# Perceiver weights loaded in an earlier stage, output sums summed in place, expert weights cut in halved chunks

### What is the reference?

```
xn = layernorm(x); ln = layernorm(latents)        # x here is the context, latents are the 512 rows
q = ln @ Wq                                       # 512 -> 1024, 16 heads of 64
k, v = split(concat(xn, ln) @ Wkv)                # 589 keys
attn = softmax(where(mask, q k^T / 8, -max))
out = layernorm((attn @ v) @ Wout)                # the read-out
x = x + out
y = layernorm(x); e = argmax(x @ Wg.T)            # one of 8 experts per row
x = x + gelu((y * s_e + b_e) @ W1_e + b1_e) @ W2_e + b2_e
```

### What was edited?

- The slots stage loads the raw parts of Wq and Wkv once its gate products are done, cuts them between its own steps on ScalarE and VectorE, and copies Wout to a scratch in memory. Some of its tiles (SnT, qT, kT, AT, y) now lie in the room of WhhT. Wq and Wkv stay in SBUF until the program's end.
- The latents stage has no separate raw tile of its output: it lies in the tile of the low part, so ScalarE waits for the store of two batches ago before it writes the raw values and not after.
- The perceiver starts without weight blocks. V has its high and low columns swapped for odd heads, so that the two halves of the output are added in place in O; the low part of O is cut on GpSimd. The wait for the store of O moves from the VectorE sum to the ScalarE cut of the high part.
- After the last key and value products, SyncE loads Wout and batch 0's output into the room of Wq and Wkv; Wout is cut in the perceiver's last four steps.
- In the experts stage a chunk has one expert, there are sixteen chunks, two per batch, and the raw chunk has two buffers. A chunk is loaded when the one two before it is cut, in the queue ahead of the next batch's loads.

```diff
 def build_slots(...)
+            sp.wait_ge(*pe_s.at(0, "gi", C - 1, 2))
+            for n, (name, t, h) in enumerate(parts):
+                if n >= 3:
+                    sp.wait_ge(cut_lo, 2 * (n - 2))
+                sp.dma_start(stage(n), rows(a["L1_xattn_" + name])[:, :, h * D:(h + 1) * D]).then_inc(part_in[n % 3], 16)
+            sp.dma_start(Wout_s, a["L1_xattn_Wout"]).then_inc(copied, 16)
...
+            def kept_hi(n):
+                part, raw, hi, _ = kept[n]
+                act.wait_ge(part_in[part % 3], 16 * (part // 3 + 1))
+                act.activation(hi, raw, ACT.Copy).then_inc(cut_hi, 1)
...
+            def kept_lo(n):
+                _, raw, hi, lo = kept[n]
+                dve.wait_ge(cut_hi, n + 1)
+                dve.tensor_tensor(lo, raw, f32(hi), ALU.subtract).then_inc(cut_lo, 1)
...
                 copy(("v", j), v[:, j, :])
+                for n in ((0,), (1,), (2, 3), (4, 5))[j]:
+                    kept_lo(n)
 def build_latents(...)
-        full = two("full", [P, C, Z])
+        full = [f32(z[:, :, :]) for z in z_lo]
...
-                    act.wait_ge(*dve_s.before(i, "lo", m, C - 1))
+                    act.wait_ge(z_out[m], i * 32 + 32)
 def build_perceiver(...)
-            w_sync(sp, 0, 2)
             load(0)
-            w_sync(sp, 2)
             sp.wait_ge(mask_row, 2)
...
+            def ahead():
+                sp.wait_ge(*pe_s.after("K", PAIRS - 1, 1))
+                sp.wait_ge(*pe_s.after(*v_unit(QUADS - 1, NC - 1)))
+                sp.dma_start(f32(Wout[1]), Wout_s.rearrange("(k p) n -> p k n", p=P)).then_inc(wout_in, 16)
+                for b in range(AHEAD):
+                    for n in range(2):
+                        sp.dma_start(f32(o_next[n][:, b * BP:(b + 1) * BP, :]), o_s[n][b:b + 1].rearrange("b k p t -> p (b k) t")).then_inc(o_ahead, 16)
...
+            def low_part(p):
+                pool.wait_ge(*act_s.after("O hi", p))
+                pool.tensor_tensor(Os[1][:, :], O[:, :], f32(Os[0][:, :]), ALU.subtract).then_inc(*pool_s.mark("O lo", p))
...
+                if t == 2 and g >= 3 and g % 2 == 1:
+                    low_part((g - 3) // 2)
+            low_part(PAIRS - 1)
...
-                    copy(low[:, :], Oc[HD:P, :], "low", g - 2)
+                    x, p = g % 2, (g - 2) // 2
+                    if x == 0 and p > 0:
+                        act.wait_ge(*pool_s.after("O lo", p - 1))
+                    copy(O[x * HD:(x + 1) * HD, :], Oc[(1 - x) * HD:(2 - x) * HD, :], "low", g - 2)
...
+                        if p > 0:
+                            act.wait_ge(o_out, 32 * p)
...
+                if STEPS <= n < STEPS + 4:
+                    act.wait_ge(wout_in, 16)
+                    act.activation(wout_part(0, n - STEPS), f32(wout_part(1, n - STEPS)), ACT.Copy).then_inc(*act_s.mark("hi", "Wout", n - STEPS))
...
-                    if x == 0 and p > 0:
-                        dve.wait_ge(o_out, 32 * p)
-                    dve.tensor_tensor(O[x * HD:(x + 1) * HD, :], Oc[0:HD, :], low[:, :], ALU.add).then_inc(*dve_s.mark("O", g))
+                    r = slice(x * HD, (x + 1) * HD)
+                    dve.tensor_tensor(O[r, :], Oc[r, :], O[r, :], ALU.add).then_inc(*dve_s.mark("O", g))
 def build_experts(...)
-    NCH = 8
+    NCH = 2 * B
...
-        raw = g_both[:, 0:CW]
+        raws = [g_both[:, n * CW:(n + 1) * CW] for n in range(2)]
...
-                if n > 0:
-                    sp.wait_ge(*dve_s.after("chunk lo", n - 1))
+                if n >= 2:
+                    sp.wait_ge(*dve_s.after("chunk lo", n - 2))
...
-            w_sync(sp, 0, 1)
-            load_o(0, 0, K // 2)
-            w_sync(sp, 1, 2)
-            load_o(0, K // 2, K)
             load_x(0)
+            load_chunk(0)
+            load_chunk(1)
             for b in range(B):
                 if batch(b + 1):
                     load_o(b + 1)
                     load_x(b + 1)
-                load_chunk(b)
-                store_chunk(b)
+                for n in (2 * b, 2 * b + 1):
+                    store_chunk(n)
+                    if n + 2 < NCH:
+                        load_chunk(n + 2)
...
                 if now:
-                    shifts(b)
+                    shifts(2 * b)
+                    shifts(2 * b + 1)
                     read_out(b, 3)
```

More of the change, by code:

```diff
@@ L944, in _, with build_slots @@
                     w_vector(dve, 3, NW)
-def build_slots(nc, orders, a, si_s, vo_s):
+def build_slots(nc, orders, a, si_s, vo_s, Wq, Wkv, Wout_s):
     B = si_s.shape[0]
@@ L975, in build_slots @@
         gate = [sb(f"gate{n}", [P, BS]) for n in range(3)]
-        SnT = sb("SnT", [P, C, BS])
-        qT, kT = sb("qT", [P, BS]), sb("kT", [P, BS])
+        SnT = WhhT[:, :, 0:BS]
+        qT, kT = WhhT[:, 0, 2 * D:2 * D + BS], WhhT[:, 1, 2 * D:2 * D + BS]
         v = si
         A = sb("A", [P, NP, P])
-        AT = sb("AT", [P, NP, P])
+        AT = WhhT[:, 2, 2 * D:2 * D + NP * P].rearrange("p (j k) -> p j k", k=P)
         amx, asum = sb("amx", [P, NP]), sb("asum", [P, NP])
-        y = sb("y", [P, NP, D])
+        y = WhhT[:, 0:NP, D:2 * D]
         stats, mv = sb("stats", [P, NP, 6]), sb("mv", [P, NP, 2])
@@ L1019, in build_slots @@
             dve_s.alias(("read", "gh", n), ("gh", n, C - 1))
+        parts = [("Wq", Wq, 0), ("Wq", Wq, 1)] + [("Wkv", Wkv, h) for h in range(4)]
+        part_in, cut_hi, cut_lo = [sem(f"part{n}_in") for n in range(3)], sem("cut_hi"), sem("cut_lo")
+        copied = sem("copied")
+        stage = lambda n: WihT[:, :, n % 3 * D:(n % 3 + 1) * D]
+        kept = [(n, stage(n)[:, c:c + 2, :], t[0][:, c:c + 2, h * D:(h + 1) * D], t[1][:, c:c + 2, h * D:(h + 1) * D])
+                for n, (_, t, h) in enumerate(parts) for c in range(0, C, 2)]
         block = ctx.enter_context(nc.Block())
@@ L1043, in _ @@
             sp.wait_ge(out, 16 * NP)
+            sp.wait_ge(copied, 16)
         @block.gpsimd
@@ L1145, in _ @@
                         act.activation(gate[n][:, :], gate[n][:, :], func).then_inc(*act_s.mark(name, c))
+            for n in range(6):
+                kept_hi(n)
             for j in range(NP):
@@ L1151, in _ @@
                                    accum_out=asum[s, j:j + 1]).then_inc(*act_s.mark("A", j, b))
+                kept_hi(6 + j)
+            for n in range(6 + NP, len(kept)):
+                kept_hi(n)
         @block.vector
@@ L1217, in _ @@
                 copy(("AT", j), AT[:, j, :])
+                kept_lo(6 + j)
                 dve.wait_ge(*pe_s.at(0, "y", j))
@@ L1333, in _ @@
             for m in range(2):
-                pool.memset(full[m][:, :, :], 0.0).then_inc(setup, 1)
+                pool.memset(full[m], 0.0).then_inc(setup, 1)
             def invert(i, m):
@@ L1475, in _, with read_out_tiles, build_perceiver @@
                            .then_inc(*dve_s.mark("lo", m, c))
-def build_perceiver(nc, orders, a, z_s, o_s, xs_s, mask_s):
+def read_out_tiles(Wq, Wkv, T):
+    flat = lambda t: t[:, :, :].rearrange("p c n -> p (c n)")
+    return ([flat(t).rearrange("p (k d) -> p k d", d=512) for t in Wq],
+            [flat(t).rearrange("p (k t) -> p k t", t=T) for t in Wkv])
+def build_perceiver(nc, orders, a, z_s, o_s, xs_s, mask_s, Wq, Wkv, Wout_s):
     B = z_s[0].shape[0]
@@ L1522, in build_perceiver @@
         PTh, PTl = (sb(n, [P, RING, T], F32R) for n in ("PTh", "PTl"))
-        low = sb("low", [HD, T])
+        O = sb("O_sum", [P, T])
         Os = pair("O", [P, T])
-        O = f32(Os[1][:, :])
         least, rs = (sb(n, [P, 2, NT]) for n in ("least", "rs"))
@@ L1536, in build_perceiver @@
         z_in, o_out, blank = sem("z_in"), sem("o_out"), sem("blank")
+        wout_in, o_ahead = sem("wout_in"), sem("o_ahead")
+        AHEAD = 1
+        Wout, o_next = read_out_tiles(Wq, Wkv, T)
+        wout_part = lambda n, k: Wout[n][:, 2 * k:2 * k + 2, :]
         dup = [sem(f"dup{m}") for m in range(2)]
         pe_s, act_s, dve_s, pool_s = (Marks(sem(n), orders) for n in ("products", "act", "dve", "pool"))
[L1540 to L1545, removed]
         flat = [t[:, :, :].rearrange("p t k -> p (t k)") for t in Pr]
-        slots = [t[:, 0:2048] for t in flat]
         mrow = [t[0:1, 2048:2048 + B // 2 * SKP].rearrange("o (b s) -> o b s", s=SKP) for t in flat]
-        w_sync, w_scalar, w_vector, w_cut = load_and_split(st, weights, "w", slots)
         q_of = lambda n: (n - 1) // LEAD + 1 if n % LEAD == 1 and (n - 1) // LEAD + 1 < PAIRS else None
@@ L1583, in values @@
             src = bank_of[u][0:n, 0:J * QH * HD].rearrange("p (j h d) -> p j h d", j=J, d=HD)
-            to = V[q % 2][0:n, j:j + J, :, :]
-            return src, to[:, :, :, 0:HD], to[:, :, :, HD:P]
+            src = src.rearrange("p j (h r) d -> p (j h) r d", r=2)
+            to = V[q % 2][0:n, j:j + J, :, :].rearrange("p j (h r) (x d) -> p (j h) (r x) d", r=2, d=HD)
+            return src, to[:, :, 0:4:3, :], to[:, :, 1:3, :]
         block = ctx.enter_context(nc.Block())
```

(65 more changed lines are left out.)

30 lines of the change are left out of this document (9 added, 21 removed).

### Where does the old version spend its time?

One profiled execution on the slowest core, in us unless ns is written; L12 is line 12 of the kernel. 1 busy time (PEld: TensorE's weight loads), 2 busy tenths in 40 slices (PEclk: granted clock), 3 DMA queues, 4 the chain that ended last, 5 costly groups with the idle time before them and its releaser, 6 DMA issues. The chain is left out here.

```text
span 3114.8 us, 43373 instructions
## 1 busy us (share of the span) xinstructions
PE 2756.6 (88%) x15650; PEld 2323.5 (75%) x15650; DVE 2101.4 (67%) x4249; ACT 1575.4 (51%) x3064; POOL 1466.0 (47%) x1087
## 2 busy tenths in 40 slices
PE   6788889986868499999999999999999998689687
PEld 5677777765434389898898988989889897577476
DVE  4766666661338577777777877777777777457655
ACT  2333333321104467676776767767677676101175
POOL 2454444331001155555555555556555565356555
PEclk9899999996975699999999999999999999789899
DMA  5111111114018732323223232233322311857474
GB/s 180 50 49 53 53 53 53 39 35 169 1 50 323 282 70 69 97 70 111 66 69 97 76 105 66 69 100 79 99 68 67 97 51 44 290 203 242 176 263 169
DMA packets 184000, 335.11 MB, mean 108 GB/s; under 512 B 52008, under 2 KB 58155, under 8 KB 176749
## 3 DMA queue, kind: packets, MB, share of 16 engines
q1 hardware_dynamic: 161553, 257.30, 27.9%
q0 software_dynamic: 11680, 45.02, 3.9%
q10 hardware_dynamic: 10560, 30.08, 2.5%
HBM read 164.30 MB, written 146.61 MB: 100 GB/s over the span
## 5 line engine op out<-in xcount | busy, mean ns | idle before, releaser
L1671 POOL TENSOR_SCALAR pa_Pr<-pa_Pr,pa_rs 128x590 f32<-128x590 f32 x512 | 904.1, 1770 | 671.9 <-DVE pa_rs L1898 671.8
L1902 DVE TENSOR_REDUCE pa_least<-pa_S 128x1 f32<-128x590 f32 x512 | 390.5, 763 | 186.3 <-PE pa_S L1735 184.3
L1827 ACT ACTIVATE pa_Pr<-pa_S,pa_least 128x590 f32<-128x590 f32 x512 | 385.8, 753 | 110.0 <-DVE pa_least L1902 105.3
L1852 DVE TENSOR_TENSOR pa_PTl<-pa_W,pa_PTh 128x512 fp32r<-128x512 f32 (+1 forms) x640 | 414.9, 681 | 11.1 <-ACT pa_PTh L1796 8.0
L1796 ACT ACTIVATE pa_PTh<-pa_W 128x512 fp32r<-128x512 f32 (+1 forms) x640 | 366.8, 596 | 96.4 <-PE pa_W L1746 82.2
L1746 PE MATMUL pa_W<-pa_ident,pa_Pr 128*128 128x128 f32 (+1 forms) x2560 | 367.5, 274 | 7.2 <-DVE pa_PTl L1852 5.8
L1746 PEld LDWEIGHTS pa_W<-pa_ident,pa_Pr 128*128 128x128 f32 (+1 forms) x2560 | 302.2, 142 | 37.4 <-DVE pa_PTl L1852 11.8
L1760 PE MATMUL pa_O<-pa_PTh,pa_V 128*128 128x512 f32 (+1 forms) x640 | 288.6, 451 | 16.2 <-DVE pa_PTl L1852 12.2
L1761 PE MATMUL pa_O<-pa_PTl,pa_V 128*128 128x512 f32 (+1 forms) x640 | 252.5, 394 | 0.0
L1733 PE MATMUL pa_S<-pa_U,pa_Qh 128*128 128x296 f32 (+1 forms) x1024 | 228.0, 304 | 7.7 <-DMA pa_Um<-pa_U 7.4
L1735 PE MATMUL pa_S<-pa_Um,pa_Ql 128*128 128x296 f32 (+1 forms) x1024 | 223.4, 300 | 0.0
(11 more groups left out here) (470 smaller groups left out, 6808.1 us busy)
## 6 DMA issues: line engine op xcount, KB each, us to landing
xs_s<-pa_Ql SPq DMA_DIRECT2D x57, 576.0 KB
pa_Um<-pa_U SPq DMA_DIRECT2D x128, 147.5 KB
pa_Qh<-pa_Qh SPq DMA_DIRECT2D x128, 128.0 KB
o_s<-pa_O_hi SPq DMA_DIRECT2D x64, 256.0 KB, 2.0
o_s<-pa_O_lo SPq DMA_DIRECT2D x64, 256.0 KB, 2.3
ex_o_hi<-o_s SPq DMA_DIRECT2D x7, 2048.0 KB, 11.0
ex_o_lo<-o_s SPq DMA_DIRECT2D x7, 2048.0 KB, 16.1
z_s<-la_z_hi ACTq DMA_DIRECT2D x8, 1180.0 KB, 7.3
```

What stands on the lines that cost most here:

```text
L1671: pool.tensor_scalar(p, p, rs[:, g % 2, t:t + 1], None, ALU.mult).then_inc(*pool_s.mark("probs", n))
L1827: act.activation(Pr[g % 2][:, t, :], scored[n % 2], ACT.Exp, scale=-1.0, bias=least[:, g % 2, t:t + 1], accum_out=rs[:, g % 2, t:t + 1]).t ...
L1852: dve.tensor_tensor(out, src, f32(hi_ap), ALU.subtract).then_inc(*dve_s.mark(*name))
L1902: dve.tensor_reduce(least[:, g % 2, t:t + 1], scored[n % 2], AX, ALU.min).then_inc(*dve_s.mark("least", n))
```

### What were the times without the change?

| | us |
|---|---|
| time, median of 3 (3119.6 to 3123.5) | 3122.7 |
| time of the profiled execution | 3116.6 |
| its span | 3114.8 |
| TensorE busy, share of the span | 2756.6, 88% |
| VectorE busy | 2101.4, 67% |
| ScalarE busy | 1575.4, 51% |
| GpSimd busy | 1466.0, 47% |
| TensorE busy from 1100 to 2600 us (perceiver) | 1465.3 of 1500 |
| GpSimd busy there | 878.7 of 1500 |
| GpSimd's setup of the perceiver ends at | 1056.9 |
| last TensorE work of the perceiver, first issue of the experts stage | about 2639, 2645.6 |
| TensorE waiting for an experts' weight chunk, 4 times | 19.7, longest 9.5 |
| VectorE waiting for a store of the output sum, 7 times | 25.7, longest 4.7 |
| DMA share from 780 to 910 us (slots) | 0.00 |

### What happened to the run time?

Change in run time: -2.2%.

The kernel after the change takes 3052.8 us (3049.7 to 3056.5, four runs) against 3123.1 us (3119.6 to 3125.9): a ratio of 0.9782, 95% interval 0.9769 to 0.9794, or 70 us less. The prediction was 3078 us, range 3060 to 3098. The profiled executions differ by 64 us (3050.9 against 3114.8 us of span), as the one of before was 6 us under its median and the one of after at its median.

A forecast was written before the change was run, and what follows sets the result against it. The prediction took TensorE to bound the perceiver, with the time to be gained at the seams. Its sum was 3122.7 - 5 - 18 - 15 - 10 + 4 = about 3079 us; it predicted 3078 us, range 3060 to 3098.

The forecast's parts named there:

- TensorE busy 1465 of 1500 us means that VectorE's work is off the path: Perceiver: TensorE is the limit, so taking 64 low parts of 0.69 us off VectorE lies off the path.
- VectorE no longer waits on the output stores: Perceiver: VectorE is freed of its wait for the stores of the output, counted as 5 us gained.
- GpSimd has room for the low part: Perceiver: GpSimd, busy 879 of 1500 us, can take the low parts at an estimated 1.3 us each.
- the strongest case against: Perceiver: GpSimd's low part delays transposes by 0.8 us in each of 64 pairs, 51 us, giving 3130 us; chance of slower 0.03.
- The perceiver's start: Perceiver's start: with weights present, scores start some 18 us earlier; slots-stage cuts and the latents' single buffer cost about 2 each.
- The experts stage's start: Read-out: with Wout and the first batch present, the first result comes near 2655, 17 us gained, less 2 for drain cuts.
- The chunks: Experts' batches: loads issued ahead give 31 us a batch, 18 us gained over three; four bank waits of about 2 us return 8.

### Why the prediction missed the range

The change made the kernel 70 us faster, 45 were forecast. By the traces, which differ by 64 us, the experts stage gave 29.0 us and the perceiver's start 15.8, near the 27 and 14 forecast; the drain at the perceiver's end took 8.2; and the perceiver's steady part gave 27.3 us where 5 were forecast. The main cause of what was measured beyond the forecast is one instruction: the cut of the output sum's low part, 64 times 0.69 us on VectorE, that GpSimd does now. The measure is the stretch from the high cut of the output sum in pair 0 of the heads to that in pair 60. With the low part put back on VectorE alone the stretch goes from 1428.2 to 1452.6 us, which is its old length (1452.3), and the kernel's ratio to the old one from 0.978 to 0.986; with it moved alone in the old kernel the stretch takes 1433.8 us, 18.5 us less, and that kernel is 19 us faster (ratio 0.9938). The 70 us as a whole have no single cause: taken back one at a time, the low part costs the new kernel 23 us, the early weights 19 us and the halved chunks 17 us, each good to some 6 us.

**The step that failed: TensorE busy 1465 of 1500 us means that VectorE's work is off the path.** It was wrong: the low part's place on VectorE was put at nothing and measured 18.5 us alone and 24.4 us on top of the rest. From pair 2 to pair 60 TensorE was busy for 1371.2 of 1405.0 us before and for 1364.0 of 1381.4 us after, with the same products: of the 23.6 us that went, 16.4 were idle time (33.8 to 17.4 us) and 7.2 were time shown as busy. 23.0 us of the idle time before were waits for VectorE, each of at most 1.0 us; 7.6 us are left after, and 22.3 us stand there again with the low part back on VectorE. A busy share of 97.6% thus left room for 24 us. What the prediction should have read is VectorE's order: the low part stood, with a wait for ScalarE of 0.3 us on average, ahead of the reciprocal and of the row minimum of the next step, and delayed them by 0.9 us in every pair. The gain lies where these waits were. Before, TensorE waited for VectorE 0.2 us in an even pair, 0.5 us in pairs 8k+6 and 1.2 us in the last pair of a batch (8k+7); after, only 0.3 us in the last, and these pairs gained 0.4, 0.8 and 1.1 us. Pairs 8k+1 and 8k+3 had no such wait, pairs 8k+5 have the same of 0.8 us in both kernels, and none of them gained. Why the waits fall on these pairs stays open.

The Trainium skill (Perfetto Trace Analysis, Identifying the Most-Contended Engine) states that the matmul busy share is not a good measure of how close TensorE is to its limit, and that MFU (matmul work done, as a share of the peak) and the busy share of weight loads are to be used. The trace agrees as far as it goes: weight loads were busy for 1246.3 of 1405.0 us, 88.7%, and for 90.4% after. The Trainium skill (Perfetto Trace Analysis, Tensor Engine Instruction) also states that VectorE, ScalarE and GpSimd work strictly first in, first out. The trace agrees: the reciprocal behind the low part started 1.26 us after the high cut, and 0.33 us with the low part gone.

**VectorE no longer waits on the output stores: 5 us.** The wait is real (25.7 us in 7 times before). With this wait alone put back into the new kernel the stretch takes 5.7 us more. So the term was right in size, but only with the low part off VectorE: with both put back the stretch takes 1453.1 us, 0.5 more than with the low part alone. The wait on VectorE would also cost 12 us in the last pairs of the new kernel, where the stores stand behind the loads made ahead; that was not in the sum, and belongs to the new order of the queue.

**GpSimd has room for the low part.** Right: it takes 1.29 us there (1.3 was estimated), and the strongest case against, 0.8 us on each pair and a time of 3130 us, did not come. The Trainium skill (GPSIMD Engine Reference, Engine selection) advises VectorE for elementwise work, as GpSimd takes about twice as long with two inputs. The trace agrees on the ratio, 1.29 against 0.69 us; the slower engine was still the better place, by 24 us.

**The perceiver's start: 18 us, less 4 for the cuts in the slots stage and the latents' shared tile.** Right in sum. The scores start at 1077.0 instead of 1092.8 us, 15.8 earlier. Inside, both sides were larger. The latents stage starts 4.3 us later (2 forecast) and the perceiver 5.9 us later (4 forecast; first issue at 1055.3 against 1049.4). From there the scores come 21.8 us sooner (21.7 us into the stage instead of 43.5). With the weights loaded late again the kernel's ratio is 0.9844, 19 us worse, and pair 0 comes 18.4 us later. The first product waited for z, as forecast, and came 9.2 us into the stage. Of the 27.3 us of the steady part 2.5 lie between the first scores and pair 0 and are due to the early weights too.

**The experts stage's start: 17 us, less 2 in the drain.** Mis-sized. The first product comes 2.4 us into the stage instead of 12.2, and its first result is read 16.9 instead of 26.7 us in: 9.8 us, not 17, because VectorE now waits until 2624.7 us for ScalarE's cut of the router's small weights, and ScalarE waits 18.2 us for the small loads of this stage. With whole chunks back the first product still comes 2.4 us into the stage, so this part is not owed to the chunks; no run took the early load of Wout and of the first batch back alone. In the drain the loss is 8.2 us and not 2. By the trace, ScalarE waits 4.6 us for a store that stands behind the loads made ahead, and TensorE, having stood still for 4.6 us, resumes with products of 0.63 us where 0.39 is usual: its granted clock was 0.50 from 2591 to 2600 us, the lower level of 1.2 GHz, and 1.00 from 2578 to 2586 us. What each of these costs of the 8.2 us no run separates. The two windows after the change (length, busy time and instructions of PE, PEld, DVE, ACT and POOL, then granted clock, DMA share, GB/s):

```profile
2578.00:2586.00 8.00, 7.44 (x48) 6.19 (x47) 7.08 (x14) 5.98 (x13) 7.34 (x5) 1.00 1.05 389
...
2591.00:2600.00 9.00, 7.58 (x25) 6.04 (x26) 6.47 (x10) 5.38 (x11) 2.24 (x2) 0.50 0.17 61
```

**The chunks: 18 us, less 8 for the second product in the same bank: 10 us.** Under-sized, with the right mechanism. The three batches behind the first store of a chunk fell from 116.5 to 94.8 us, 21.7 us. A batch takes 31.6 us, as forecast (31), but the old ones took 38.8 us on average and not the 36.8 us of the one interval that was read. Of TensorE's old wait of 19.7 us for the loads, 18.3 lay in these three batches, and all of it is gone; with fewer gaps its granted clock there rose from 0.87 to 0.96. The waits for the bank are 6.0 us and not 8, and not four of 2 us: one takes 5.7 us, in the first batch, and the three batches have 0.3 us of them. With whole chunks back the three batches take 115.7 us again, and the kernel 17 us more. The transfers that the old load stood behind were 5 MB (two of 2048 KB and the rows), not the 3 MB of the forecast. From the first issue to the first store the stage gained 12.5 us (40.2 for 52.7 us), with the wait for the bank inside, and behind the fourth it lost 5 us (305.3 for 300.0 us).

The terms outside the perceiver's steady part summed to 39 us and came to 37 (64 us in the traces less 27). The miss of 25 us is the 22 us of the steady part and the 6 us by which the profiled run before lay under its median, less those 2, with 1 us of rounding.

### What carries over to other kernels?

A TensorE that is busy for 98% of a stretch does not prove that another engine's work there is free: look at what an instruction of that engine, with its wait, stands in front of in its own order, and whether TensorE's short waits for that engine add up. Here moving 0.7 us with a wait out of such a place paid 18 to 24 us in 60 pairs, though the new engine takes nearly twice as long for it. Stores that another engine waits for should not be queued behind large loads made ahead: behind 6 MB, ScalarE waited 4.6 us for one, and VectorE 15.4 us where the wait was put on it.

### What was not expected of the hardware?

- The profile's TensorE busy time absorbs part of a delay: 23.6 us less time for the same products was 16.4 us less idle and 7.2 us less busy, at a granted clock of 1.00 in both.
- The wait for the store and the low part on VectorE cost 5.7 and 24.4 us alone and 24.8 us together in the same stretch: undoing one part at a time gives costs that do not add.
- Between profiled runs of identical instructions the experts stage took 435.7 to 440.2 us, so a difference of under 5 us in that stage of a single trace says little.
